# Three attentions of a transformer block: maxima turned in pairs of groups, values in smaller pieces, 8-bit weight steps moved

### What does this kernel compute?

```python
# LN: layer norm; mha: 16 heads of 16 columns, softmax over keys, bias on q, k, v
def L0_xattn(x, ctx):
    x = self_output(mha(x, ctx, ctx), x, co)     # first attention: 77 context rows are keys and values
    x = self_output(mha(x, x, x), x, so)         # second attention: 256 rows of x itself
    return self_output(gelu(x @ fi + b), x, fo)  # 256 -> 1024 -> 256
x = x + L0_xattn(LN(x), ctx)
x = x + quantize_e4m3(LN(x)).astype(float16) @ quantize_e4m3(weight).astype(float16).T + bias
x = x + mha_masked(LN(x), ctx, ctx, mask) @ Wo + bo   # third attention: 77 context rows
x = x + mixture_of_8_experts_top2(LN(x))
```

### What does the change do?

In the context attentions (the first and the third) the maxima are turned two groups at a time: mt(1) turns groups 0 and 1 with four matmuls into both halves of obank 1, then two copies follow (by ScalarE); mt(3) does the same for groups 2 and 3 (copies by VectorE). All four maxima phases now stand ahead of the first turning, and the two idle matmuls ahead of mt(0) are gone. The copy of the values is now a phase of its own (v_copy), in the first attention on VectorE in place of ScalarE. In the second attention the projection of the values is issued in four pieces, one of which goes between the first turning and the first exponentials; the maxima 5 and the turning of group 2 move up; mt(3) stands ahead of the sums pv(1, 0), where it stood behind them; and the weight steps, until now two behind ex(3, 0) and five behind ot(0), go behind maxima 7 (two), ahead of o_t(0) (one) and behind it (four). No arithmetic is changed.

```diff
--- before.py
+++ after.py
@@ -113,7 +113,8 @@
     stack = {0: [("q", a), ("ctx",), ("k", a), ("qs", a, 0), ("ks", a, 0), ("qs", a, 1)],
              1: [("k", a), ("q", a), ("ks", a, 0), ("qs", a, 0), ("ks", a, 1), ("mx", a, 0), ("mx", a, 2), ("split", a, 0), ("qs", a, 1)],
              2: [("q", a), ("qs", a, 0), ("qs", a, 1)]}[a]
-    values = [("vproj", a, s) for s in STREAMS] if a < 2 else []
+    values = [[("vproj", a, s, t) for t in range(ATT[a]["kt"])] for s in STREAMS] if a < 2 else [[], []]
+    copied = [("v_copy", a)] if a < 2 else []
 
     def maxima(*us):
         return [("mx", a, u) for u in us]
@@ -132,14 +133,14 @@
 
 
     if ctx:
-        scores = maxima(0) + split(0) + maxima(1) + split(1) + values + maxima(2) + split(2) + mt(0) + ex(0, 0) + mt(1) + maxima(3) + split(3)
-        scores += ex(0, 1) + mt(2) + ex(1, 0) + mt(3) + ([("b_split",)] if a == 2 else []) + ex(1, 1) + pv(0, 0, 1)
+        scores = maxima(0) + split(0) + maxima(1) + split(1) + maxima(2) + split(2) + values[0] + maxima(3) + split(3) + values[1] + mt(1)
+        scores += ex(0, 0, 1) + copied + mt(3) + ex(1, 0) + ([("b_split",)] if a == 2 else []) + ex(1, 1) + pv(0, 0, 1)
         scores += [("o_t", a, 0)] + pv(1, 0, 1) + [("ot", a, 0)]
     else:
-        scores = maxima(1) + values[:1] + maxima(3) + split(1) + maxima(4) + mt(0) + ex(0, 0) + values[1:] + maxima(6) + split(2)
-        scores += mt(1) + ex(1, 0) + maxima(5) + ex(0, 1) + maxima(7) + split(3) + mt(2) + ex(1, 1) + pv(0, 0) + ex(2, 0) + pv(0, 1)
-        scores += pv(1, 0) + mt(3) + ex(3, 0) + [("w8_setup", 0)] + pv(1, 1) + [("o_t", a, 0)] + ex(2, 1) + ex(3, 1) + pv(2, 0, 1)
-        scores += [("ot", a, 0), ("w8_setup", 1)] + pv(3, 0, 1)
+        scores = maxima(1) + values[0] + maxima(3) + split(1) + maxima(4) + mt(0) + values[1][:1] + ex(0, 0) + values[1][1:] + maxima(6) + split(2)
+        scores += mt(1) + maxima(5) + ex(1, 0) + copied + ex(0, 1) + mt(2) + maxima(7) + split(3) + [("w8_setup", 0)] + ex(1, 1)
+        scores += pv(0, 0) + ex(2, 0) + pv(0, 1) + mt(3) + pv(1, 0) + ex(3, 0) + pv(1, 1) + [("w8_setup", 1), ("o_t", a, 0), ("w8_setup", 2)]
+        scores += ex(2, 1) + ex(3, 1) + pv(2, 0, 1) + [("ot", a, 0)] + pv(3, 0, 1)
     return stack + scores + [("o_t", a, 1), ("ot", a, 1), ("ao_t", a), ("oproj", a)]
 
 
@@ -152,7 +153,7 @@
     + attention_phases(0)
     + layernorm(1) + [("z_t", 1)]
     + attention_phases(1)
-    + layernorm(2) + [("z_t", 2), ("ffn1", 0), ("mask_setup",), ("ffn1", 1), ("w8_setup", 2), ("ffn2",)]
+    + layernorm(2) + [("z_t", 2), ("ffn1", 0), ("mask_setup",), ("ffn1", 1), ("w8_setup", 3), ("ffn2",)]
     + layernorm(3) + [("k", 2), ("vproj", 2), ("x_add",), ("ex_hi", 0)]
     + [("stats", 4), ("aggr", 4), ("rstd", 4), ("k_lo",), ("norm", 4), ("z_fp8",), ("ffn8",), ("ks", 2, 0), ("ex_hi", 1)]
     + layernorm(5) + [("z_t", 5)]
@@ -218,7 +219,12 @@
 
 def on_scalar(a, g):
 
-    return g == 0 or a == 1 and g < 3
+    return g < 2 or a == 1 and g < 3
+
+
+def turned_with(a, g):
+
+    return (g - 1, g) if ATT[a]["ctx"] else (g,)
 
 
 def projected(ph):
@@ -243,12 +249,12 @@
 
 
 KEEP_UP = {
-    ('z_t', 0): (24, 0), ('q', 0): (4, 0), ('mx', 0, 0): (0, 1), ('mt', 0, 0): (2, 0), ('mt', 0, 3): (1, 0),
+    ('z_t', 0): (24, 0), ('q', 0): (4, 0), ('mx', 0, 0): (0, 1), ('mt', 0, 3): (1, 0),
     ('ot', 0, 1): (2, 0),
     ('ao_t', 0): (4, 0), ('z_t', 1): (13, 0), ('k', 1): (8, 0), 
     ('ot', 1, 1): (4, 0), ('ao_t', 1): (5, 0), ('z_t', 2): (13, 0), ('ffn1', 0): (7, 0),
     ('k', 2): (1, 0), ('x_add',): (6, 8), ('z_fp8',): (1, 0), ('ffn8',): (8, 0), ('z_t', 5): (17, 0), ('q', 2): (5, 0),
-    ('mt', 2, 0): (2, 0), ('mt', 2, 3): (1, 0), ('ot', 2, 0): (1, 0),
+    ('mt', 2, 3): (1, 0), ('ot', 2, 0): (1, 0),
     ('ot', 2, 1): (3, 0), ('ao_t', 2): (5, 0), ('z_t', 6): (13, 0), ('router',): (1, 0),
 }
 
@@ -660,16 +666,13 @@
                 elif ph == ("mx", 0, 0):
 
                     a_.activation(ident_r[:, :], ident, ACT.Copy).then_inc(ident_ready, 1)
-                elif name == "vproj" and ph[1] < 2:
-                    a = ph[1]
-                    kt = ATT[a]["kt"]
-                    np_ = P if kt == 2 else NK
-                    if ph[2] == 1:
-                        eng.wait_ge(v_full, a + 1)
-                        for s in STREAMS:
-                            a_.activation(Vx[a][s][0:np_, 0:kt, :, 0:HD], obank[0][0:np_, s * S:s * S + kt * P].rearrange("p (t h d) -> p t h d", t=kt, d=HD),
-                                          ACT.Copy).then_inc(v_copied, 1)
-                elif name == "vproj":
+                elif ph == ("v_copy", 1):
+
+                    eng.wait_ge(v_full, 2)
+                    for s in STREAMS:
+                        a_.activation(Vx[1][s][:, :, :, 0:HD], obank[0][:, s * S:(s + 1) * S].rearrange("p (t h d) -> p t h d", t=TT, d=HD),
+                                      ACT.Copy).then_inc(v_copied, 1)
+                elif ph == ("vproj", 2):
                     a = ph[1]
                     kt = ATT[a]["kt"]
                     np_ = P if kt == 2 else NK
@@ -718,7 +721,8 @@
                     a_.activation(table_out[:, 0:1], table_in[:, 0:1], ACT.Exp)
                 elif name == "mt" and on_scalar(*ph[1:]):
                     eng.wait_ge(max_turned, 4 * ph[1] + ph[2] + 1)
-                    a_.activation(max_t[:, ph[2], :], obank[1][:, 0:S], ACT.Copy).then_inc(max_copied, 1)
+                    for i, gr in enumerate(turned_with(*ph[1:])):
+                        a_.activation(max_t[:, gr, :], obank[1][:, i * S:(i + 1) * S], ACT.Copy).then_inc(max_copied, 1)
                 elif name == "o_t" and ph[2] == 1:
 
                     weighed = BLOCK_OF["ex", ph[1], 0, 0] + 2 * ATT[ph[1]]["kt"]
@@ -949,7 +953,13 @@
                         ins.then_inc(c.counted("dve_read", s), 1)
                 elif name == "mt" and not on_scalar(*ph[1:]):
                     eng.wait_ge(max_turned, 4 * ph[1] + ph[2] + 1)
-                    v.tensor_copy(max_t[:, ph[2], :], obank[1][:, 0:S]).then_inc(max_copied, 1)
+                    for i, gr in enumerate(turned_with(*ph[1:])):
+                        v.tensor_copy(max_t[:, gr, :], obank[1][:, i * S:(i + 1) * S]).then_inc(max_copied, 1)
+                elif ph == ("v_copy", 0):
+
+                    eng.wait_ge(v_full, 1)
+                    for s in STREAMS:
+                        v.tensor_copy(Vx[0][s][0:NK, 0, :, 0:HD], obank[0][0:NK, s * S:s * S + P].rearrange("p (h d) -> p h d", d=HD)).then_inc(v_copied, 1)
                 elif name == "o_t" and ph[2] == 0:
 
                     weighed = BLOCK_OF["ex", ph[1], 0, 0] + ATT[ph[1]]["kt"]
@@ -994,11 +1004,12 @@
                     setup(v.tensor_copy(f8, mag, saturate=False))
                 elif ph == ("w8_setup", 1):
                     setup(v.tensor_copy(small, f8))
+                elif ph == ("w8_setup", 2):
                     setup(v.tensor_scalar(mag, raw8, FP8_MAX, -FP8_MAX, ALU.min, ALU.max))
                     setup(v.tensor_scalar(large, mag, 0.5, None, ALU.mult))
                     setup(v.tensor_copy(f8, large, saturate=False))
                     setup(v.tensor_copy(large, f8))
-                elif ph == ("w8_setup", 2):
+                elif ph == ("w8_setup", 3):
                     setup(v.tensor_scalar(large, large, 2.0, None, ALU.mult))
                     setup(v.tensor_tensor(large, large, small, ALU.subtract))
                     setup(v.tensor_tensor(mag, mag, mag, ALU.mult))
@@ -1236,16 +1247,15 @@
                                            lambda k: feat[:, k, :] if name != "k" or not ATT[ph[1]]["ctx"] else ctx_t[:, k, :])
                         fill(last, s, ph)
                 elif name == "vproj" and ph[1] < 2:
-                    a, s = ph[1:]
+                    a, s, t = ph[1:]
                     at = ATT[a]
                     weights_of(at["w"] + "v")
                     if a == s == 0:
                         eng.wait_ge(obank_zero, 2)
-                    for t in range(at["kt"]):
-                        np_ = NK if at["ctx"] else P
-                        left = (lambda k: ctx_t[:, k, 0:NK]) if at["ctx"] else (lambda k: feat[:, k, tile(t)])
-                        last = project(obank[0][0:np_, s * S + t * P:s * S + (t + 1) * P], left, lambda k: W(at["w"] + "v", k, s * P, (s + 1) * P))
-                    if s == 1:
+                    np_ = NK if at["ctx"] else P
+                    left = (lambda k: ctx_t[:, k, 0:NK]) if at["ctx"] else (lambda k: feat[:, k, tile(t)])
+                    last = project(obank[0][0:np_, s * S + t * P:s * S + (t + 1) * P], left, lambda k: W(at["w"] + "v", k, s * P, (s + 1) * P))
+                    if s == 1 and t == at["kt"] - 1:
                         last.then_inc(v_full, 1)
                 elif name == "vproj":
                     a = ph[1]
@@ -1323,16 +1333,18 @@
                                 if q == TT - 1 and h == (1 if ATT[a]["ctx"] else 0):
```

(12 more changed lines are left out.)

### Where does the old version spend its time?

The page is one execution under the profiler, slowest core; times in us unless marked ns, Lnnn a source line. Parts: engine busy times, 40 slices in busy tenths (PEclk is TensorE's granted clock), DMA queues, the critical chain, the costliest instruction groups (busy, mean ns, idle before and its releaser), DMA issues.

```text
span 134.7 us, 2655 instructions; the slowest of 8 cores (133.9 to 134.7 us)
## 1 busy us (share of the span) xinstructions
PE 125.5 (93%) x998; PEld 103.6 (77%) x998; DVE 83.2 (62%) x250; ACT 61.8 (46%) x137; POOL 49.7 (37%) x93
## 2 busy tenths in 40 slices
PE   6987999999999999998999998899999999999990
PEld 6877986488898776646979997799787658887680
DVE  2426275356356985547584999763284386669872
ACT  4324537659377288753345804557414452050100
POOL 8600433605998551000380002426012699840000
PEclk9999999999999999999999999999999999999999
DMA  3999999830000008900000000000000000000002
GB/s 108 168 313 251 303 363 317 282 122 0 0 0 0 7 0 287 342 1 0 0 0 5 0 0 0 0 5 0 2 0 0 5 0 0 0 0 0 5 0 78
DMA packets 3920, 9.98 MB, mean 74 GB/s; under 512 B 1247, under 2 KB 2244, under 8 KB 3268
## 3 DMA queue, kind: packets, MB, share of 16 engines
q1 hardware_dynamic: 3764, 9.80, 23.0%
q10 hardware_dynamic: 144, 0.02, 0.2%
HBM read 9.55 MB, written 0.26 MB: 73 GB/s over the span
## 4 chain that ended last, share of the span: by engine, by line
PE 61%; DVE 24%; issue 4%; ACT 3%; POOL 3%; DMA 3%; DVEq 0%; POOLq 0%; ACTq 0%
PE ring L1181 11%; PE ring L1171 6%; PE obank L1192 5%; PE ring L1292 5%; PE ring L1287 4%; PE ring L1319 3%; PE ring L1351 3%; PE ring L1359 3%; DMA X<-in_x 3%; PE ring L1220 2%; PE obank L1181 2%; DVE stats L834 2%; PE obank L1334 2%; PE ring L1322 2%; PE ring L1406 2%
## 5 line engine op out<-in xcount | busy, mean ns | idle before, releaser
L1171 PE MATMUL ring<-busy 128*128 128x256 f32 x154 | 26.1, 316 | 1.8 <-POOL busy L502 1.1
L1171 PEld LDWEIGHTS ring<-busy 128*128 128x128 f32 x154 | 22.2, 212 | 3.0 <-POOL busy L502 1.1
L715 ACT ACTIVATE probs<-ring 77x512 f32<-77x512 f32 (+1 forms) x32 | 17.4, 593 | 6.8 <-PE ring L1359 6.5
L948 DVE TENSOR_REDUCE mxv<-ring 128x2 f32<-128x512 f32 x16 | 9.9, 684 | 1.9 <-PE ring L1322 1.9
L658 ACT ACTIVATE q_hi<-ring,col 128x256 fp32r<-128x256 f32 (+1 forms) x12 | 5.1, 426 | 11.8 <-PE ring L1181 11.5
L529 POOL TENSOR_TENSOR rstd<-mv,half_neg 128x1 f32<-128x1 f32 x6 | 3.3, 552 | 19.1 <-DVE mv L839 19.1
L547 POOL CAST mpad<-mxv 128x8 fp32r<-128x8 f32 x12 | 2.4, 197 | 21.3 <-DVE mxv L946 15.8
L566 POOL TENSOR_TENSOR w_lo<-w,w_hi 128x512 fp32r<-128x512 f32 x8 | 10.2, 1304 | 0.0
L921 DVE SCALAR_TENSOR_TENSOR q_lo<-ring,col,q_hi 128x256 fp32r<-128x256 f32 (+1 forms) x12 | 4.9, 418 | 7.9 <-ACT q_hi L658 7.7
L531 POOL TENSOR_TENSOR rstd<-mv,half_neg 128x2 f32<-128x2 f32 x4 | 2.8, 701 | 18.1 <-DVE mv L846 18.1
L946 DVE TENSOR_REDUCE mxv<-ring 128x4 f32<-128x308 f32 x16 | 6.8, 472 | 4.2 <-PE ring L1319 3.9
(11 more groups left out here) (215 smaller groups left out, 295.0 us busy)
## 6 DMA issues: line engine op xcount, KB each, us to landing
w<-in_weights SPq DMA_DIRECT2D x4, 1024.0 KB, 11.6
w<-in_weights SPq DMA_DIRECT2D x6, 256.0 KB, 8.5
w<-in_weights SPq DMA_DIRECT2D x2, 768.0 KB, 11.8
row<-in_rows SPq DMA_DIRECT2D x1, 1408.0 KB, 9.4
X<-in_x SPq DMA_DIRECT2D x1, 256.0 KB, 3.7
w_raw<-in_w_t SPq DMA_DIRECT2D x1, 256.0 KB
out<-X SPq DMA_DIRECT2D x2, 128.0 KB, 1.8
ctx_raw<-in_ctx SPq DMA_DIRECT2D x1, 77.0 KB
```

The costliest lines, as they stand in the source:

```text
L715: a_.activation(probs[s][0:np_, 2 * (gb % 2) + row_half(s, ph[3]), :], b[0:np_, :], ACT.Exp, scale=QSCALE).then_inc(c.counted("act_read", ...
L948: ins = v.tensor_reduce(mxv[:, gr, :, p, ph[2] // 2 % 2], b[:, :].rearrange("p (t k) -> p t k", t=TT), AX.X, ALU.max)
L1171: mm(b[:, 0:2 * P], busy[:, 0:P], busy[:, :], start=True, stop=True)
```

### How fast was the old version?

| what | value |
|---|---|
| median of 3 runs (lowest to highest) | 136.62 us (136.48 to 137.19) |
| the profiled execution's own time | 136.56 us |
| its span, slowest core | 134.7 us (cores 133.9 to 134.7) |
| TensorE busy, matmuls | 125.5 us (93%) |
| TensorE busy, weight loads | 103.6 us (77%) |
| VectorE busy | 83.2 us (62%) |
| ScalarE busy | 61.8 us (46%) |
| GpSimd busy | 49.7 us (37%) |
| chain that ended last | TensorE 61%, VectorE 24%, issue 4%, ScalarE, GpSimd and DMA 3% each |
| granted TensorE clock | 1.0 on seven cores, 0.997 on one |

### Did it help?

Slower: a run takes 3.6% more time than it did.

The changed kernel takes 141.88 us (median of 4 runs, 141.62 to 142.63) beside 136.87 us (136.48 to 137.19) before: ratio 1.0361, 95% interval 1.0315 to 1.0406. It is slower by 3.6%. The profiled execution took 141.72 us.

A forecast was written before the change was run, and what follows sets the result against it. TensorE bounds the kernel on the whole (125.5 of 134.7 us), but short hand-overs to other engines count where the change acts. Gains 0.8 + 0.3 + 0.5 = 1.6 us, rounded down to 1.5: 135.1 us, range 134.3 to 136.1.

The forecast's parts named there:

- drop the two idle matmuls of the third attention: Context attentions, ahead of the first turning: two filling matmuls fewer in each, 0.50 us for two, partly inside a wait.
- the slower case: Value piece delays all exponentials 0.55 us, context attentions pay turning and double copy in full: 137.9 us; slower 0.05.
- 8-bit weight steps off the second attention's end: Between the second attention's last normalisations: steps move to where VectorE idles, taking about 0.8 us from the path.
- The middle of the second attention: Before the last six exponentials, ScalarE waits 0.78 us; turning the last group one sum earlier gives back 0.3 us.
- a piece of the values ahead of the first exponentials: Second attention: half of a 1.16 us pair stands ahead of the first exponential; booked at zero.
- The context attentions at full clock: First and third attention: fewer filling matmuls and halved copy waits against a second 0.39 us copy; 0.25 us gained each.

### Why was the prediction wrong?

**The main cause.** The kernel is slower because TensorE's granted clock falls to half in the third attention on some of the cores (9 of 32 in four runs), each of which then ends about 7 us later. The change put a fourth round of narrow score matmuls directly behind the first three and took away the two idle matmuls that had followed the third. On the ten fallen cores that have a trace (four kernels) the clock falls 3.8 to 4.9 us after the first of these rounds began (by stretches of 0.2 us), in the fourth round or in the matmuls behind it, and comes back 17.1 us later on each; on core 0 of the changed kernel that is from 100.2 to 117.2 us (by the mean clocks of 0.54 in the stretch of 2 us from 100 us and 0.69 in that from 116 us). With the third attention alone changed the kernel took 143.78 us with 15 of 32 cores fallen; with the third attention alone put back it took 135.26 us with none; with the new order kept and two idle matmuls ahead of each of the last two rounds it took 135.50 us with none.

**The step that failed.** The forecast counted it as a gain to drop the two idle matmuls of the third attention (0.50 us), since they were work that nobody used and lay partly inside a wait, and it put nothing down for the clock. They were what held the clock. The old order of the third attention without them fell as well (141.74 and 141.57 us, one core of eight in each of two runs), and with them it did not (none of 32 cores). The new order with them behind the fourth round fell in three of five runs (7 of 40 cores); with them between the third and the fourth round no core fell so in 32. So both parts matter: the matmuls, and their place before the fourth round. The clock before was 1.0 on seven cores and 0.997 on one, and the forecast took that as given for the sequence after; neither its range (134.3 to 136.1 us) nor the slower case that it priced (137.9 us, from a delayed chain of exponentials and from longer turnings and double copies) has a term for the clock.

**Why the busy share did not warn.** TensorE was busy for 2.00 of 2.00 us in each stretch of 2 us from 96 to 102 us on a core that fell (core 0) and on one that did not (core 3). From 96 us on no idle time leads up to the fall. The Trainium skill, "TensorE: Matmul & The Clock Gate", section "Why this matters for your kernels", advises against long idle gaps between bursts of matmuls to avoid drops of throughput in mid-kernel. Here the drop came without a gap; the measurement decides, and an absence of gaps is not enough.

**8-bit weight steps off the second attention's end.** The forecast was 0.8 us less between two groups of transposes. They stand 1.17 us apart where they stood 1.85 us apart: 0.68 us. This was right in mechanism, and nearly in size.

**The middle of the second attention.** The forecast was 0.3 us from turning the last group one sum earlier, and nothing lost by a piece of the values ahead of the first exponentials. The last six exponentials start at 54.64 us where they started at 54.96 us, with the attention's start 0.02 us apart (27.62 and 27.64): 0.30 us sooner. But the wait just before them did not shrink (0.92 us after, 0.78 us before), so the time came from the phases ahead of it and not from that wait. The piece of the values was not free either: against the attention's start the first exponentials begin 0.18 us later (46.52 us, where 46.36 us before). The size of the sum was right by luck, its reason was not.

**The context attentions at full clock.** The forecast was 0.25 us each. The third gained 0.23 us on a core that kept its clock, but the pairs and the halved waits for copies gained nothing on balance: with the same new order and two idle matmuls put back ahead of the fourth round it took 14.32 to 14.36 us, where 14.32 to 14.34 us before. What it gained is the time of the two idle matmuls, the very ones that held the clock. The first gained 0.76 us, a term sized too small: its exponentials had run in four stretches with ScalarE waiting between them, from 20.52 to 25.85 us on core 1 before,

```profile
20.52 1.08 ACT L715 ACTIVATE probs<-ring 77x512 f32<-77x512 f32 x2 [0.55 <-PE ring L1359]
...
24.77 1.08 ACT L715 ACTIVATE probs<-ring 77x512 f32<-77x512 f32 x2 [0.39 <-PE ring L1359]
```

and now run in one stretch of 4.19 us (core 0):

```profile
20.58 4.19 ACT L718 ACTIVATE probs<-ring 77x512 f32<-77x512 f32 x8 [0.27 <-PE ring L1371]
```

With two groups turned at a time ScalarE goes through eight exponentials without a stop, and on ScalarE the double copy is paid once, ahead of them. The rows show where the time went; no run separates the pairs from the other two edits in that attention, the copy of the values moved to VectorE and the two idle matmuls dropped there.

**The sum.** At full clock the change gains 1.97 us by the stages on one core (0.76 + 0.98 + 0.23), where 1.6 us was forecast. The clock costs 7.6 us on a core on which it falls (21.67 us for the third attention instead of 14.09 us), and the slowest core sets the time. With the third attention put back whole the kernel took 135.26 us, and with its new order and four idle matmuls inside the rounds 135.50 us.

**What stays open.** Why some cores fall and others do not, with the same program in the same execution, no run here shows. Eight of the ten score matmuls of a round have 64 rows and 78 columns, where the idle matmuls have 128 rows and 256 columns, but no run changed their shape, so it is not shown that this is what lets the clock fall. Two idle matmuls between the third and fourth round were enough on all eight cores of the traced execution; that execution was long (149.94 us) by a fall elsewhere, on one core at 8 to 10 us, behind a wait of 2.30 us for weights. Another run with them (137.80 us) has a shorter drop of the clock on one core, whose place is not known.

### What carries over to other kernels?

Before an idle matmul is removed, or narrow matmuls are gathered into one long row, look at what else holds the clock there: a gain of 0.25 us was forecast, and 7 us were at stake. Look at the granted clock in every slice and on every core, and not at the busy share alone, since one fallen core of eight sets the time. Two wide matmuls inside the narrow rounds held the clock here, but they took back all that the third attention's new order had gained (14.32 to 14.36 us, where 14.32 to 14.34 us before). So ask what a new order is worth with its clock held: here the 0.9% that stay come from the first two attentions, and the third could as well have been left as it was (135.26 us).

### What was not expected of the hardware?

The granted clock fell to half while TensorE was busy without a gap, and in the runs in which it did so it was on 1 to 5 cores of the eight. Four idle matmuls, placed inside the score rounds, decide between 135.5 us and 141.9 us. The half clock lasted for 17.1 us on each of the ten fallen cores with a trace, whatever ran at its end: on core 0 of the changed kernel it came back during idle matmuls (117.2 us), on core 1 during transposes (118.0 us). In the first attention four score rounds also stand close together (eight matmuls with 78 columns each, without the two of 312 columns), with a projection of the values between the last two, and there the clock stayed at 1.0, though two idle matmuls were taken out there too.
